# Two attention heads in 64 rows of the array each, with their matmuls issued in pairs

**Trace summary.** One profiled execution on the slowest core, in us unless ns is written; L12 is line 12 of the kernel. 1 busy time (PEld: TensorE's weight loads), 2 busy tenths in 40 slices (PEclk: granted clock), 3 DMA queues, 4 the chain that ended last, 5 costly groups with the idle time before them and its releaser, 6 DMA issues. The chain is left out here.

```text
span 2859.9 us, 47663 instructions
## 1 busy us (share of the span) xinstructions
PE 2726.6 (95%) x14606; PEld 1823.2 (64%) x14606; DVE 1779.7 (62%) x3522; ACT 1562.9 (55%) x2211; POOL 207.0 (7%) x302
## 2 busy tenths in 40 slices
PE   7989999999999999999999999999898999999998
PEld 4558855545555455554555555588887888888886
DVE  3555587868777687776877877467764333333332
ACT  3336516656666566565665666866664434444442
POOL 4220000000000000000000002100000000000000
PEclk9999969999999999999999999999999999999999
DMA  4558970221122211222022220211114000000000
GB/s 176 203 207 291 279 229 6 59 56 39 25 59 59 56 26 39 59 59 56 8 56 59 58 57 9 74 52 51 44 37 170 15 9 22 22 22 22 22 15 8
DMA packets 105705, 201.25 MB, mean 70 GB/s; under 512 B 11040, under 2 KB 57376, under 8 KB 97184
## 3 DMA queue, kind: packets, MB, share of 16 engines
q1 hardware_dynamic: 105504, 198.77, 23.8%
HBM read 114.32 MB, written 83.89 MB: 69 GB/s over the span
## 5 line engine op out<-in xcount | busy, mean ns | idle before, releaser
L1405 ACT ACTIVATE probs<-ps 128x1024 f32<-128x1024 f32 (+3 forms) x960 | 852.0, 936 | 494.8 <-PE ps L1059 492.0
L1744 DVE TENSOR_REDUCE cmax<-ps 128x1 f32<-128x512 f32 (+4 forms) x1408 | 768.3, 581 | 144.7 <-PE ps L1034 119.5
L1034 PE MATMUL ps<-k_stack,q_stack 96*128 96x512 f32 (+4 forms) x1920 | 699.9, 411 | 7.7 <-DVE cmax L1744 1.6
L1034 PEld LDWEIGHTS ps<-k_stack,q_stack 96*128 96x128 f32 x1920 | 356.3, 194 | 415.0 <-DVE cmax L1744 267.9
L1059 PE MATMUL ps<-q_stack,k_stack 128*128 128x512 f32 (+2 forms) x1920 | 578.9, 387 | 22.7 <-issue 20.2
L1076 PE MATMUL ps<-probs,v_aug 128*32 128x512 f32 (+3 forms) x3840 | 476.9, 569 | 0.7 <-POOL probs L837 0.6
L1741 DVE CUSTOM_DVE_ANT_0 masked<-ps,mask_qk 128x512 bf16<-128x512 f32 x512 | 353.1, 690 | 180.7 <-PE ps L1034 178.0
L1059 PEld LDWEIGHTS ps<-q_stack,k_stack 128*128 128x128 f32 x1920 | 351.2, 193 | 106.8 <-ACT probs L1405 35.4
L1216 PE MATMUL ps<-a_hi,ffw_rest 128*128 128x512 f32 x640 | 252.0, 394 | 0.3 <-PEq L1243 0.3
L1216 PE MATMUL ps<-a_lo,ffw_rest 128*128 128x512 f32 x640 | 249.1, 389 | 0.0
L1570 ACT ACTIVATE full<-ps,cols 128x512 f32<-128x512 f32 x128 | 88.0, 688 | 281.9 <-PE ps L1216 281.9
(11 more groups left out here) (224 smaller groups left out, 3105.2 us busy)
## 6 DMA issues: line engine op xcount, KB each, us to landing
k_stack<-k_hi SPq DMA_DIRECT2D x32, 544.0 KB, 8.3
v_aug<-v_aug SPq DMA_DIRECT2D x16, 1088.0 KB, 14.5
ffw_in<-ffw SPq DMA_DIRECT2D x8, 1408.0 KB, 8.7
ffw_hi<-ffw_hi_st SPq DMA_DIRECT2D x8, 1408.0 KB, 4.8
ffw_lo<-ffw_lo_st SPq DMA_DIRECT2D x8, 1408.0 KB, 5.7
k_stack<-k_lo SPq DMA_DIRECT2D x16, 544.0 KB, 7.3
v_aug<-vx_st SPq DMA_DIRECT2D x32, 256.0 KB, 3.4
v_aug<-vm_st SPq DMA_DIRECT2D x32, 256.0 KB, 3.8
```

The source lines that it names most:

```text
L1034: nc.tensor.matmul(chunk_ps[(ti, m)][:, 0:w], q_stack[par][0:96, hl, q0:q0 + P], k_stack[par][0:96, hl // 2, first:first + w], start=True, ...
L1405: nc.scalar.activation(probs[:, n % NP_SLOTS, :, first:TILE], sc_ps[n % 2][:, :, first:TILE], ACT.Exp, scale=SCALE).then_inc(exp_done, 1)
L1744: nc.vector.tensor_reduce(dst, chunk, AX.X, ALU.max).then_inc(max_taken, 1)
```

**Timings so far.**

- measured time: 2867.45 us (2866.96 to 2867.69, 3 runs)
- span of the profiled execution: 2859.9 us
- TensorE matmul busy: 2726.6 us, 95%
- VectorE busy: 1779.7 us, 62%
- ScalarE busy: 1562.9 us, 55%
- matmuls for the maxima (L1034): 1920, the first at 375.7 us, the last at 1798.5 us
- matmuls for the scores (L1059): 1920
- matmuls with the values (L1076): 3840
- exponentials (L1405): 960, 852.0 us busy, 936 ns each
- maxima without mask (L1744): 1408, 768.3 us busy, 581 ns each
- maxima with mask (L1741): 512, 353.1 us busy, 690 ns each

**Computes.**

```python
tokens = jnp.concatenate([jnp.broadcast_to(P, (Bb, NPERSIST, D)), mem_tok, x], axis=1)
aqkv = tokens @ Wqkv_attn.T
q, k, v = jnp.split(aqkv, 3, axis=-1)
q, k, v = (to_heads(q), to_heads(k), to_heads(v))      # [B, 16, N, 16]
scores = jnp.einsum('bhnd,bhmd->bhnm', q, k) / jnp.sqrt(jnp.float32(dh))
scores = jnp.where(causal, scores, jnp.float32(-1000000000.0))
attn = jax.nn.softmax(scores, axis=-1)
o = jnp.einsum('bhnm,bhmd->bhnd', attn, v).transpose(0, 2, 1, 3).reshape(Bb, N, D)
y = o @ Wo.T
y = jax.nn.gelu(y @ ffW1.T + ffb1) @ ffW2.T + ffb2
out = y[:, NPERSIST + Tt:, :]                          # only the 1024 real queries are kept
```

**Modification.** Each head of a pair gets 64 rows of its own: rows 0 to 47 and 64 to 111 hold the two heads' three products, the two rows behind each hold the negated maximum. Each matmul reads only its own head's 48 (maxima) or 50 (scores) rows instead of 96 or 128. The list of the maxima's chunks is ordered so that two heads' chunks of the same queries and keys follow one another, and the schedule keeps such a pair in one place. The turn of the maxima comes after four chunks instead of three, masked chunks are written to two buffers in turn, VectorE leaves out the padding keys of a chunk that begins before the first key, the stacks are loaded with 12 transfers instead of 9, and GpSimd no longer clears the query stacks.

```diff
+HEAD_ROWS = P // 2
+MAX_K = 3 * DH
+SCORE_K = MAX_K + 2
+K_PARTS, Q_PARTS = (0, 1, 0), (0, 0, 1)
...
-        for hl in range(GROUP):
+        for pair in range(GROUP // 2):
             at = end - sum(sizes)
             for s, w in enumerate(sizes):
-                out.append((hl, qt, s, at, w, s == len(sizes) - 1))
+                out += [(2 * pair + e, qt, s, at, w, s == len(sizes) - 1) for e in range(2)]
                 at += w
...
-TURN_LAG = 3
+TURN_LAG = 4
...
+def pair_cut(e):
+
+    entry = MAX_CYCLE[e]
+    return bool(entry and entry[2] is not None and entry[2] % 2)
...
+    start -= pair_cut(start)
     order = [(0, e) for e in range(start, len(MAX_CYCLE))] + [(1, e) for e in range(start)]
     n = len(order)
-    return start, [order[n * i // places:n * (i + 1) // places] for i in range(places)]
+    cuts = [n * i // places for i in range(places + 1)]
+    cuts = [c - (0 < c < n and pair_cut(order[c][1])) for c in cuts]
+    return start, [order[a:b] for a, b in zip(cuts, cuts[1:])]
...
-        masked = sb("masked", [P, TILE], BF16)
+        masked = sb("masked", [P, 2, TILE], BF16)
...
+                for stack, units, parts_of in ((k_stack, k_units, K_PARTS), (q_stack, q_units, Q_PARTS)):
                     for e in range(2):
...
+                        for n, part in enumerate(parts_of):
+                            first = HEAD_ROWS * e + DH * n
+                            sp.dma_start(stack[par][first:first + DH, 0:GROUP // 2, :].bitcast(F32),
+                                         at(units[part])[:, e].rearrange("o r h n -> (o r) h n")).then_inc(unit_loaded[par], 16)
...
-                nc.tensor.matmul(chunk_ps[(ti, m)][:, 0:w], q_stack[par][0:96, hl, q0:q0 + P], k_stack[par][0:96, hl // 2, first:first + w],
+                rows = slice(HEAD_ROWS * (hl % 2), HEAD_ROWS * (hl % 2) + MAX_K)
+                nc.tensor.matmul(chunk_ps[(ti, m)][:, 0:w], q_stack[par][rows, hl // 2, q0:q0 + P], k_stack[par][rows, hl // 2, first:first + w],
                                  start=True, stop=True).then_inc(max_ready, 1)
...
                 for e in range(PAIR):
-                    hl = PAIR * pair + e
+                    rows = slice(HEAD_ROWS * e, HEAD_ROWS * e + SCORE_K)
                     dst = sc_ps[n % 2][:, e, :]
                     q0 = ti * TILE
-                    mm = nc.tensor.matmul(dst[:, at:TILE], k_stack[par][:, hl // 2, k * P:(k + 1) * P],
-                                          q_stack[par][:, hl, q0 + at:q0 + TILE], start=True, stop=True)
+                    mm = nc.tensor.matmul(dst[:, at:TILE], k_stack[par][rows, pair, k * P:(k + 1) * P],
+                                          q_stack[par][rows, pair, q0 + at:q0 + TILE], start=True, stop=True)
...
-                    dst, chunk = cmax[ti][:, qt, hl, slot:slot + 1], chunk_ps[(ti, m)][:, 0:w]
+
+                    dst, chunk = cmax[ti][:, qt, hl, slot:slot + 1], chunk_ps[(ti, m)][:, max(0, FIRST_KEY - at):w]
```

More of the change, by code:

```diff
@@ L495, in build @@
         N_KV = 2 * KD
-        N_UNIT = 3 + 6 + 1
+        N_UNIT = 2 * (len(K_PARTS) + len(Q_PARTS)) + 1
         N_PERS = 2 + HEADS // GROUP
@@ L606, in store_tile @@
                     sp.dma_start(dst, src).then_inc(proj_stored["vm"], 16)
-            k_units = [t.rearrange("b (g q r) n -> (b g) r q n", g=HEADS // GROUP, q=GROUP // 2) for t in k_dram]
-            q_units = [t.rearrange("b (g h e r) n -> (b g) e r h n", g=HEADS // GROUP, h=GROUP // 2, e=2) for t in q_dram]
+            k_units, q_units = ([t.rearrange("b (g h e r) n -> (b g) e r h n", g=HEADS // GROUP, h=GROUP // 2, e=2) for t in ts]
+                                for ts in (k_dram, q_dram))
             v_units = v_dram.rearrange("b g p t n -> (b g) p t n")
@@ L614, in at @@
                     return t[bass.ds(u, 1)]
[L617 to L620, removed]
+                for stack, units, parts_of in ((k_stack, k_units, K_PARTS), (q_stack, q_units, Q_PARTS)):
                     for e in range(2):
-                        first = 32 * n + DH * e
-                        dst = q_stack[par][first:first + DH, :, :].rearrange("p (h e) n -> p e h n", e=2)[:, e]
-                        sp.dma_start(dst.bitcast(F32), at(q_units[part])[:, e].rearrange("o r h n -> (o r) h n")).then_inc(unit_loaded[par], 16)
+                        for n, part in enumerate(parts_of):
+                            first = HEAD_ROWS * e + DH * n
+                            sp.dma_start(stack[par][first:first + DH, 0:GROUP // 2, :].bitcast(F32),
+                                         at(units[part])[:, e].rearrange("o r h n -> (o r) h n")).then_inc(unit_loaded[par], 16)
                 sp.dma_start(v_aug[par][:, :, :], at(v_units).rearrange("o p t n -> (o p) t n")).then_inc(unit_loaded[par], 16)
@@ L644, in store_neg @@
                 for hl in range(GROUP):
-                    sp.dma_start(q_stack[par][96:98, hl, ti * TILE:(ti + 1) * TILE].bitcast(F32),
+                    first = HEAD_ROWS * (hl % 2) + MAX_K
+                    sp.dma_start(q_stack[par][first:first + 2, hl // 2, ti * TILE:(ti + 1) * TILE].bitcast(F32),
                                  neg_row[2 * hl:2 * hl + 2, :].bitcast(F32)).then_inc(neg_stored[ti], 16)
@@ L794, in _ @@
                                     base=-FIRST_KEY, pattern=[[0, 1]], channel_multiplier=1).then_inc(consts_made, 1)
-            for n in range(2):
-                nc.gpsimd.memset(q_stack[n][:, :, :].bitcast(F32), 0.0).then_inc(stacks_cleared, 1)
             for ti in range(HALVES):
                 nc.gpsimd.memset(cmax[ti][:, :, :, :], -3e38).then_inc(stacks_cleared, 1)
-            pool.wait_ge(stacks_cleared, 4)
             for n in range(2):
-                nc.gpsimd.memset(k_stack[n][96:128, :, :].bitcast(F32), 1.0).then_inc(stacks_cleared, 1)
+                for e in range(2):
+                    first = HEAD_ROWS * e + HEAD_ROWS // 2
+                    pool.wait_ge(stacks_cleared, HALVES + 2 * n + e)
+                    nc.gpsimd.memset(k_stack[n][first:first + HEAD_ROWS // 2, :, :].bitcast(F32), 1.0).then_inc(stacks_cleared, 1)
             pool.wait_ge(stacks_cleared, 6)
@@ L1733, in max_half @@
                 half = HALVES * u + ti
-                for m, (hl, qt, slot, _, w, diagonal) in enumerate(MAX_CHUNKS[ti]):
+                for m, (hl, qt, slot, at, w, diagonal) in enumerate(MAX_CHUNKS[ti]):
                     n = len(MAX_CHUNKS[0]) * ti + m
                     dve.wait_ge(max_ready, MAX_UNIT * u + n + 1)
-                    dst, chunk = cmax[ti][:, qt, hl, slot:slot + 1], chunk_ps[(ti, m)][:, 0:w]
+                    dst, chunk = cmax[ti][:, qt, hl, slot:slot + 1], chunk_ps[(ti, m)][:, max(0, FIRST_KEY - at):w]
                     if diagonal:
                         dve.sem_inc(diagonal_seen, 1)
-                        nc.vector.tensor_tensor_reduce(out=masked[:, 0:w], in0=chunk, in1=mask_qk[:, TILE - w:TILE], scale=1.0, scalar=-3e38,
+                        nc.vector.tensor_tensor_reduce(out=masked[:, hl % 2, 0:w], in0=chunk, in1=mask_qk[:, TILE - w:TILE], scale=1.0, scalar=-3e38,
                                                        op0=ALU.add, op1=ALU.max, accum_out=dst).then_inc(max_taken, 1)
```

**Effect.** Change in run time: +4.1%.

The changed kernel takes 2985.32 us (2969.97 to 2997.79, 4 runs) against 2867.2 us on the same chip: a ratio of 1.041 (95% interval 1.0374 to 1.0446), or 118 us more. The profiled execution, the fastest of the four, has a span of 2968.3 us. Ratios compare runs within 1.5% of the fastest run of their kernel, which every run met but four of the ten of the kernel without loads further on, for which the median of the other six, 2862.5 us, is used. The first matmul for the maxima starts at 385.5 us instead of 375.7, the last at 1909.4 instead of 1798.5, so the time was lost inside the attention and, for 10 us, just ahead of it. From there to the end both kernels need about 1060 us.

The account below looks back on a forecast made before the run. TensorE was taken to bound the attention at 3.0 us per block. After the change VectorE would, at 2.33 us plus 0.3 us for waits, 2.63 us; 480 x 0.37 = 178 us less gives 2690 us, range 2590 to 2800 us.

Parts of the forecast that it names:

- the stages around the attention stay as they are: Outside the attention: the stages before and after it were expected unchanged, with no time added or saved.
- The two matmuls of a pair run side by side: TensorE's score and maxima pairs: matmuls in different rows overlap, so a pair costs about 0.25 us; TensorE needs 2.0 us per block.
- The rival that the prediction named, no overlap: Attention: matmuls in different rows don't overlap, bank waits cost some 0.05 us per block, 2890 us; slower by over 0.2%: chance 0.09.
- VectorE and its banks limit a block at full clock: Attention blocks: VectorE's work of about 2.33 us plus 0.3 us, taken for bank waits and TensorE's values, gives 2.63 us.
- The 3.0 us that the prediction took for a block before the change: Attention before the change: two score pairs, two maxima pairs and the values' matmuls on TensorE add up to 3.0 us per block.
- 2.63 us was taken for all 480 blocks: Whole attention: each of 16 x 30 = 480 blocks saves 0.37 us, 178 us in all.

**Why the prediction of 2690 us was wrong.**

The prediction said faster, by 178 us; the kernel became 118 us slower, far outside the range of 2590 to 2800 us.

**The main cause of the measured time is the load of the stacks.** Each head's keys now arrive in transfers to 16 rows (six of 272 KB) instead of 32 rows (three of 544 KB). The keys arrive at 135 GB/s instead of 218, and a unit's load takes about 24.5 us instead of 19. TensorE stood still for it for 93.0 us in all, against 1.6 us before, in 15 waits of up to 10.6 us, most of them followed by some microseconds at 1.2 GHz, and the attention began 10 us later. In the kernel before, splitting the keys' transfers into such halves, and nothing else, cost 98 us (2864.16 to 2962.5 us). In the changed kernel, leaving out the loads of all but two units took it from 2985.32 to 2862.5 us, the whole slowdown.

**The step that failed for the loss: the loads had no term in the sum.** The prediction never put a price on the transfers of the diff. Its step "the stages around the attention stay as they are" passed over the load that runs beside the attention and had been ready just in time. The shorter the blocks, the longer the wait: with the values' load moved out of the way, the wait for the rest was 29.7 us with matmuls over all rows, 59.4 us in halves, and 106.0 us where VectorE's reads were cut short as well.

The Trainium skill, "SBUF — State Buffer", section "Door 1: The DMA port swizzle", ties the bandwidth of a transfer to the number of 16 ports that its partitions reach. By its table rows 0 to 15 reach 4 ports, for about 109 GB/s, and rows 0 to 31 reach 8, for about 218 GB/s. The 218 GB/s of the keys in transfers to 32 rows agrees; the 135 GB/s in transfers to 16 rows is a quarter above the page's figure. No run here changed the ports alone: the split also doubled the number of the keys' transfers.

**The two matmuls of a pair run side by side: right.** The prediction expected about 0.25 us for a pair instead of 0.47 to 0.51. The trace has 0.23 us between one pair's start and the next's. The Trainium skill, "TensorE: Matmul & The Clock Gate", section "Part 3: Packing small matmuls — row/col tiling", says that small matmuls placed in different tiles of the array run concurrently, and this trace agrees. The rival that the prediction named, no overlap, didn't come about; the kernel went to its side of the line for other reasons.

**VectorE and its banks limit a block at full clock: right, its size a little off.** The prediction said 2.63 us per block, 2.33 for VectorE's work and 0.3 for waits. Three blocks in a row of the trace take 2.76 us each, so the waits were 0.43 us. With VectorE's reads cut to 128 columns a block took 2.25 us, so it was VectorE that set the pace. The 3.0 us that the prediction took for a block before the change is that of a full one; the 480 blocks took 1413 us, or 2.94 us each, as some are narrower.

**The step that failed for the gain: 2.63 us was taken for all 480 blocks.** The prediction counted every block at 2.4 GHz because the trace of before was at full clock. Half the streaming time for the same work, with waits for VectorE between the pairs, leave TensorE at 1.2 GHz for 448 us instead of 52, and a block there takes about 4.5 us instead of 2.76. Two sources price this, and both give estimates:

- By block lengths a microsecond at the low clock loses 1 - 2.76/4.5, or 0.39 us.
- By six executions of the kernel without loads, one program at different mean clocks (2829.47 us at 0.942, 2870.1 us at 0.917), it loses about 0.27 us.

In the kernel without loads 393 us at 1.2 GHz remained, some 349 us more than before the change, which cost 94 to 136 us by these prices. The 480 blocks that are shorter by 3.02 - 2.76 us give back 125 us, and the attention still begins 10 us later. That comes to something between 21 us gained and 21 us lost. The kernel without loads took 2862.5 us, what the kernel before takes (2864.16 us).

One experiment shows with intervals apart that the low clock costs time: in the kernel with the values' load moved out of the way, 1920 more matmuls cut the time at 1.2 GHz from 399 to 164 us and made it 19 us faster. In the kernel without loads the same addition cut it from 393 to 92 us at no cost in time; a gain of 11 to 17 us there is within the noise. That the waits for VectorE are part of the cause rests on one run: where VectorE read only 128 columns of each chunk, the clock fell only behind idle times of over 1 us. No run could hold the clock at 2.4 GHz with nothing else changed.

**The new order alone costs what the prediction's rival said.** The rival had been that matmuls in different rows don't overlap and that the wait for two of three banks costs 0.05 us per block, for 2890 us. With the loads left out and every matmul over all rows, so that nothing can overlap, the kernel took 2896.29 us, 29 us more than the kernel before, at nearly full clock. Its attention took 24 us more, which is 0.05 us per block, and began 13 us later. That the banks are the reason is not shown, as no run changed them alone. Sharing the rows then gave back 34 us (2862.5 us), little more than this cost.

**What to carry to other kernels.**

A new layout in SBUF is also a new layout for the transfers that fill it: look up in the trace when the load ends and when it is first needed, and price fewer rows per transfer with the GB/s of rows at hand. Where a load is ready just in time, a few microseconds more are multiplied by the number of units, and making the engine faster asks for it sooner still.

Making TensorE's work shorter pays in full only as long as no other engine sets the pace; if one does, the clock can come down and the time saved is spent at 1.2 GHz. Read the granted clock ahead of the busy shares: here TensorE was busy for 90 of 100 us, and the clock in the same row was 0.83.

**What the runs showed of the hardware.**

- With the same bytes to the same rows of SBUF, a unit's load took about 25 us instead of 19 when the keys came in six transfers to 16 rows instead of three to 32, with the DMA engines at a share of about 1.0 either way.
- TensorE can stay at 1.2 GHz for 14 to 17 us while a matmul runs nearly all the time (busy 11.82 of 12 us from 1156 to 1168 us), and fall there without an idle time of 1 us. With VectorE's reads cut short, it was back at 2.4 GHz within 7 us of the end of each idle time.
- Adding 1920 matmuls whose results were not needed made one kernel 19 us faster (2934.82 to 2915.83 us) and cost another nothing (2862.5 and 2845.74 us, the intervals overlap).
- One and the same program got a mean clock between 0.942 and 0.917 in six executions, and took from 2829.47 to 2870.1 us accordingly.
